# Layer 3's last batch: constant-tile products in front of five steps, and the router's exponential and coefficients ahead of the gates' work

**Profiler page.** The page is one execution under the profiler, slowest core; times in us unless marked ns, Lnnn a source line. Parts: engine busy times, 40 slices in busy tenths (PEclk is TensorE's granted clock), DMA queues, the critical chain, the costliest instruction groups (busy, mean ns, idle before and its releaser), DMA issues.

```text
span 757.2 us, 13671 instructions
## 1 busy us (share of the span) xinstructions
PE 683.0 (90%) x4542; PEld 542.3 (72%) x4542; DVE 530.2 (70%) x1563; ACT 417.4 (55%) x907; POOL 196.9 (26%) x227
## 2 busy tenths in 40 slices
PE   5787999999999999997979999888999999999984
PEld 4476999987866787775869999766753477676763
DVE  7343688857899988468758998547857466666553
ACT  3554778457666665234235555288625576566640
POOL 3213222243335451100100000127813423222301
PEclk9687899979999999999979999989999999999997
DMA  4897998672521200000051001105222000000000
GB/s 133 251 294 220 267 313 280 176 189 72 182 77 64 70 1 29 0 1 1 1 151 45 2 1 36 56 20 183 92 52 60 1 2 2 1 9 2 8 2 15
DMA packets 45408, 63.59 MB, mean 84 GB/s; under 512 B 6146, under 2 KB 26714, under 8 KB 44186
## 3 DMA queue, kind: packets, MB, share of 16 engines
q1 hardware_dynamic: 45338, 62.72, 27.6%
HBM read 44.28 MB, written 16.32 MB: 80 GB/s over the span
## 4 chain that ended last, share of the span: by engine, by line
PE 57%; DVE 20%; issue 7%; DMA 7%; ACT 5%; SPq 3%; POOL 1%; DVEq 0%; POOLq 0%; ACTq 0%
PE ps L1795 8%; PE ps L1946 6%; PE ps L1776 6%; PE ps L1948 5%; PE ps L1947 5%; DMA relpos<-arenaB 4%; PE ps L1696 4%; PE ps L1828 3%; PE ps L1842 2%; DVE PT L1188 2%; DVE hl L1464 2%; PE ps L1761 2%; DVE Sx L1176 2%; DVE PR L1456 1%; PE ps L1894 1%
## 5 line engine op out<-in xcount | busy, mean ns | idle before, releaser
L761 ACT ACTIVATE PR<-Sx,smin 128x256 f32<-128x256 f32 (+1 forms) x264 | 102.3, 447 | 59.4 <-DVE smin L1176 57.6
L1795 PE MATMUL ps<-v,PT 128*128 128x96 f32 x768 | 106.6, 285 | 6.8 <-DVE PT L1188 6.8
L1795 PEld LDWEIGHTS ps<-v,PT 128*128 128x128 f32 x768 | 99.7, 203 | 10.4 <-DVE PT L1188 10.2
L1776 PE MATMUL ps<-in_front,PR 128*128 128x128 f32 x656 | 100.1, 285 | 2.6 <-ACT PR L761 1.5
L1776 PEld LDWEIGHTS ps<-in_front,PR 128*128 128x128 f32 x656 | 76.4, 146 | 16.8 <-issue 11.4
L644 POOL TENSOR_TENSOR wl<-ring,wh 128x256 fp32r<-128x256 f32 x64 | 56.3, 886 | 75.4 <-ACT wh L873 75.4
L1246 DVE TENSOR_REDUCE smin<-ps 128x1 f32<-128x512 f32 x64 | 41.2, 685 | 43.1 <-PE ps L1828 43.1
L1188 DVE COPY PT<-ps 128x512 f32<-128x512 f32 x100 | 68.6, 686 | 2.5 <-PE ps L1776 1.9
L788 ACT ACTIVATE PR<-ps,smin 128x512 f32<-128x512 f32 x64 | 43.4, 682 | 48.7 <-DVE smin L1246 41.2
L613 POOL TENSOR_TENSOR rstd<-veps,mhalf 128x4 f32<-128x4 f32 x16 | 17.2, 1079 | 201.1 <-DVE veps L1086 201.1
L1946 PE MATMUL ps<-xh,wh 128*128 128x512 f32 x160 | 65.2, 407 | 4.1 <-DVE PR L1456 2.1
(11 more groups left out here) (321 smaller groups left out, 1390.2 us busy)
## 6 DMA issues: line engine op xcount, KB each, us to landing
relpos<-arenaB SPq DMA_DIRECT2D x48, 256.0 KB, 4.4
arenaB<-relpos SPq DMA_DIRECT2D x48, 256.0 KB, 4.2
arenaA<-cwd SPq DMA_DIRECT2D x16, 512.0 KB, 5.5
ring<-in_f_dram SPq DMA_DIRECT2D x24, 256.0 KB, 3.9
arenaA<-qpd SPq DMA_DIRECT2D x24, 192.0 KB
arenaA<-kpd SPq DMA_DIRECT2D x24, 192.0 KB
ring<-in_g_dram SPq DMA_DIRECT2D x16, 128.0 KB, 2.5
qpd<-ring SPq DMA_DIRECT2D x8, 192.0 KB, 3.9
```

The lines of the kernel that those rows point to most:

```text
L761: ins = nc.scalar.activation(PR[:, u % 2, k * w:(k + 1) * w], Sx[:, u % 2, k * w:(k + 1) * w], ACT.Exp, bias=smin[:, u % 2, k:k + 1], scal ...
L1776: ins = nc.tensor.transpose(TP[u % 2][:, P * k:P * k + P], PR[:, u % 2, P * k:P * k + P], ident[:])
L1795: ins = nc.tensor.matmul(OB[grp % 2][:, 9 * hh:9 * hh + WIDE], pt, v9[:, a:a + WIDE], start=(jt == 0), stop=(jt == last))
```

**Timings so far.**

| what | value |
|---|---|
| time, median of 3 executions | 753.04 us (752.24 to 754.55) |
| the profiled execution: its own time, its span | 759.21 us, 757.2 us |
| TensorE (PE) busy | 683.0 us, 90% |
| VectorE (DVE) busy | 530.2 us, 70% |
| ScalarE (ACT) busy | 417.4 us, 55% |
| GpSimd (POOL) busy | 196.9 us, 26% |
| granted TensorE clock, 690 to 742.0 us | 1.00 |
| granted TensorE clock, 742.0 to 747.2 us | 0.67 |
| granted TensorE clock, 747.2 to 750.6 us | 0.98 |
| chain of waits, last entry | 754.52 us, 0.48 us: DVE, sum into x (L1288) |
| constant products (L1696), 464 records | median 275 ns, longest 581 ns |

**Reference program.**

```python
# x: (4, 256, 128); last layer of reference()
x = x + tanh(g_xattn[3]) * _L3_xattn_ref(ctx_1024, _layernorm(x), ...)   # softmax attention, 8 heads, then @ Wo
x = x + tanh(g_ffn[3]) * _L3_ffn_ref(_layernorm(x), gate_w, Wu, Wv, Wo)

def _L3_ffn_ref(x, gate_w, Wu, Wv, Wo):
    B, N, D, E, R, K = (4, 256, 128, 8, 32, 2)
    logits = jnp.einsum('bnd,de->bne', x, gate_w)
    topv, topi = jax.lax.top_k(logits, K)
    w = jax.nn.softmax(topv, axis=-1)
    u = jnp.einsum('bnd,edr->bner', x, Wu)
    v = jnp.einsum('bnd,edr->bner', x, Wv)
    s = jax.nn.silu(u) * v
    Y = jnp.einsum('bner,erd->bned', s, Wo)
    y_sel = jnp.take_along_axis(Y, topi[..., None], axis=2)
    return jnp.einsum('bnkd,bnk->bnd', y_sel, w)
```

**Change tried.** On TensorE, for the last batch alone, `keep_busy` is called with 3 ahead of the product with Wo, 7 ahead of the transposes of ln9, 2 ahead of the router's products, 11 ahead of the transposes of sT and 3 ahead of y3. On ScalarE, the exponential of the router stands ahead of the tanh of the gates in its round, and for the last batch it stands one round earlier, ahead of the first gate's tanh. On VectorE, the last batch's coefficients stand ahead of its first gate; for the other batches they stay behind it.

```diff
@@ ScalarE, finished_batch(r)
+                for behind in (5, 6):
+                    b = _batch3(r, behind)
+                    if b is not None and (b == NB - 1) == (behind == 5):
+                        act.wait_ge(router_in, 2 + b + 1)
+                        c = slice(2 * b, 2 * b + 2)
+                        nc.scalar.activation(rw[:, 1, c], rw[:, 0, c], ACT.Exp).then_inc(router_exp, 1)
                 for k in range(2):
                     b = _batch3(r, 5 + k)
                     if b is not None:
...
                         nc.scalar.activation(spread[:, 0, rows_of(k)], bank[:, 0:S], ACT.Tanh, scale=0.5) \
                             .then_inc(silu3, 1)
-                b = _batch3(r, 6)
-                if b is not None:
-                    act.wait_ge(router_in, 2 + b + 1)
-                    c = slice(2 * b, 2 * b + 2)
-                    nc.scalar.activation(rw[:, 1, c], rw[:, 0, c], ACT.Exp).then_inc(router_exp, 1)
@@ VectorE, finished_batch(r)
                 b = _batch3(r, 6)
                 if b is not None:
+                    if b == NB - 1:
+                        latent_coefficients(b)
                     latent_gate(2 * b)
-                    latent_coefficients(b)
+                    if b < NB - 1:
+                        latent_coefficients(b)
@@ TensorE, finished_batch(r)
                 b = _batch3(r, 1)
                 if b is not None:
+                    keep_busy(3 if b == NB - 1 else 0, SC[0])
                     bank = room(f"wo3.{b}")
...
                 b = _batch3(r, 3)
                 if b is not None:
+                    keep_busy(7 if b == NB - 1 else 0, SC[0])
                     bank = room(f"ln9.{b}")
...
                 b = _batch3(r, 4)
                 if b is not None:
+                    keep_busy(2 if b == NB - 1 else 0, SC[0])
                     bank = room(f"router3.{b}")
...
                 b = _batch3(r, 8)
                 if b is not None:
+                    keep_busy(11 if b == NB - 1 else 0, SC[0])
                     bank = room(f"sT.{b}")
...
                 b = _batch3(r, 9)
                 if b is not None:
+                    keep_busy(3 if b == NB - 1 else 0, SC[0])
                     bank = room(f"y3.{b}")
```

**Forecast.** The prediction took the kernel's end to hang on the last batch's chain of waits, run one step after the other. Savings of 1.6 + 0.43 + 1.0 + 0.4 = 3.4 us gave 749.6 us, range 748.3 to 751.1.

**After the run.** Change in run time: -0.49%.

The changed kernel took 749.08 us (median of 20 executions, 747.24 to 753.04) against 753.17 us (20 executions, 750.01 to 758.87): 4.09 us less by the medians. The ratio estimated from all executions is 0.9951 with a 95% interval of 0.9933 to 0.9970, which is 2.3 to 5.0 us less.

A forecast was written before the change was run, and what follows sets the result against it.

The forecast's parts named there:

- The products fit into the gaps and keep the clock: Last batch, TensorE: 3, 7, 2, 11, 3 products take 0.7, 1.7, 0.5, 2.6, 0.7 us within their gaps; clock stays 2.4 GHz.
- The feared case: Last batch: clock falls all the same, eleven products take 5.3 us in a 3.4 us gap; kernel takes 755.0 us.
- The sT transposes 0.43 us and the y3 products 1.0 us shorter: Last batch, TensorE at full clock: sT transposes fall from 1.08 to 0.65 us, y3 products from 2.05 to 1.05.
- The sT transposes 1.6 us earlier: Last batch: faster uv products and coefficients ahead of the first gate end VectorE's gates at 748.0 instead of 749.57 us.
- The exponential worth 0.3 to 0.8 us: ScalarE: exponential ahead of the tanh takes 0.27 us off the chain, perhaps also in the two batches before; 0.4 in the sum.

**Why the prediction was right.**

The prediction was 749.6 us with a range of 748.3 to 751.1; the measured median is 749.08 us, 4.09 us under the kernel before where 3.4 us were forecast. The largest cause is TensorE's clock. In the last batch of layer 3 each step waits for another engine; the constant products fill those gaps and the granted clock stays at 1.00 (2.4 GHz) to the end, where it had fallen to 0.50 (1.2 GHz). With the products alone, and the old order on ScalarE and VectorE, the tail, from the product that spreads the reciprocals of the last batch's softmax sums (rb) to the last sum, fell from 22.17 to 19.14 us; with the whole change it is 18.86 us. The second cause is the new order. In the last batch (exponential one round earlier, coefficients ahead of the gate) it took 1.88 us off the tail when that alone was changed, most of which the products gain too: on top of them the order adds 0.28 us there. In batches 0 to 2 the exponential ahead of the tanh, moved alone, shortened the rounds of attention ahead of the tail by 0.84 us, from 131.33 to 130.49, and this gain the products don't have. So by the traces the products alone are worth 3.05 us, the whole order alone 2.73, both together 4.17. The ranking of the two rests on one trace of each kernel; the timed executions give 0.9966 of the time before for the products alone and 0.9958 for the order alone, each about 0.2% to either side, and don't rank them.

Step by step:

- The products fit into the gaps and keep the clock. Right: 3, 7, 2, 11 and 3 of them took 0.83, 1.73, 0.61, 2.62 and 0.83 us (forecast 0.7, 1.7, 0.5, 2.6 and 0.7), and the steps behind them still started on their true inputs. The two uv products took 1.96 us (forecast 2.1). The clock was 1.00 through them in all three traces that had the first three groups, and fell inside them in all five that had not. The feared case, products at the lower level that hold up their own step (counted at 5.3 us for the eleven), showed only where the first three groups were left out, and at a smaller price: the clock came back while the eleven ran, they took 3.24 us, and sT came 0.8 us later than with the whole change, about 0.5 of it by them.
- The sT transposes 0.43 us and the y3 products 1.0 us shorter. Right: 0.45 us from the start of sT to that of y3 (1.92 to 1.47) and 0.93 us from y3 to the last sum (2.09 to 1.16).
- The sT transposes 1.6 us earlier, by shorter uv products and by coefficients ahead of the gates. The mechanism was right and the size low: 1.92 us (13.33 to 11.41 from the product with Wo to sT). The gates follow each other every 0.79 us when both inputs are ready (741.41 and 742.20), where a gate by itself was counted at 0.87, and the coefficients began 1.53 us behind the start of uv, where 1.68 had been counted.
- The exponential worth 0.3 to 0.8 us, counted at 0.4. Its mechanism was right and the size low, 0.86 us with the whole change: the tanh of 0.27 us left the chain in each of the three batches. The rounds fell by 0.82 to 0.88 us in all five kernels that had this move, and by 0.03 at most in the two that had not.

The four terms measured 1.92, 0.45, 0.93 and 0.86 us, 4.16 against the 3.4 of the sum. So the gain was under-counted by 0.7 us, and that the median came out only 0.5 us below the forecast is in part luck: the interval of the ratio allows 2.3 to 5.0 us. The trace of the kernel before also has the earliest fall of the clock of all. With only the exponential of batches 0 to 2 moved, the last batch ran as in the kernel before with a later fall, and the stretch to the last sum took 21.65 us instead of 22.17; against that the change is worth 0.5 us less.

The two halves of the tail's gain overlap, so their parts don't add. The order of the last batch alone took 1.88 us off the tail (22.17 to 20.29), the products alone 3.03, the whole 3.31. Both work on the same path from the router to sT: at full clock the second gate's input is early and the coefficients cost little where they stood (0.28 us), and with the coefficients out of the way the later uv result matters less. What the order does not give is the end: it took 4.49 us from the start of sT to the end of the last sum in all four kernels with sT and y3 at the lower clock, and 3.11 us with the products.

What stays open is how the last fourteen products pay on average. Without the eleven ahead of sT and the three ahead of y3 the one profiled tail was only 0.33 us longer, since the clock happened to fall inside the y3 products; had it fallen ahead of sT, the loss would be up to 1.38 us, an estimate (4.49 less 3.11). The timed medians don't settle it: their intervals overlap for all four kernels with timings (0.9949 to 0.9966, each with about 0.2% to either side), since single executions of the kernel before spread over 8.9 us and of the changed one over 5.8.

**What to carry to other kernels.**

In this kernel's tail of short steps handed between engines TensorE's clock fell, and constant products sized to each gap from the timeline paid 3.0 us of 753 there. Size each group to end just before its step's input comes, and fill ahead of the place where the clock falls: eleven products begun after the fall took 3.24 us instead of 2.62 and held their step back by half a microsecond. Which of the first three groups are needed was not tried. Where a small operation feeds a long chain on another engine (an exponential of 128x2), put it ahead of the larger one that feeds work off the chain; here it paid 0.27 us in each of three batches.

**What the runs showed of the hardware.**

The instant at which the clock fell was not tied to the steps of the tail. With the same idle gaps ahead of it (1.87 and 0.56 us), it fell about 0.2 us into the uv products in the kernel before, which made them 3.62 us long, and 1.1 us into them with the order alone (2.67 us); in three other traces it fell 0.7 to 1.0 us into them and they took 2.78 to 3.11 us. In the kernel without the last two groups TensorE idled for 3.17 us and the transposes behind still ran at 1.00, and the fall came in the products after them. The Trainium skill, "TensorE: Matmul & The Clock Gate", Part 1 on the HAM clock gate, says of the rise of the clock that the counting of activity runs freely and is not reset by a kernel's start, so that the transition's place varies. These traces show a fall whose place varies by about 1 us, which agrees with it; no run here shows what sets it.

The clock is also granted at 0.50 through stretches in which TensorE does nothing (738.62 to 742.04 us with the exponential alone moved) and at 1.00 through others just as idle (747.09 to 750.51 us of the kernel before, 0.99). A clock of 1.00 over an idle stretch is therefore no sign that the next product will run at it: in the kernel before it was 0.50 from 750.50 us on, and the sT transposes started at 750.51.

Exponential and tanh followed each other on ScalarE in both orders with no load of tables between them (tanh at 740.85, exponential at 741.13 with the products alone). The Trainium skill, "ScalarE: Activation LUTs", in its part on table sets, lists both in one set, and the trace agrees.
